# Layer 2: one conditioning matrix per batch, summed on the chip, in place of a base product and a low-rank pair

### What is the reference?

```python
def _L2_cond_ref(x, w, W_base, b_base, As, Bs):
    R = 16
    ALPHA = 32.0
    SCALING = ALPHA / R
    out = jnp.einsum('btc,oc->bto', x, W_base) + b_base
    h = jnp.einsum('btc,erc->bter', x, As)
    lora = jnp.einsum('bter,eor,be->bto', h, Bs, w)
    return out + lora * SCALING
...
x = x + _L2_ffn_ref(_L2_cond_ref(x, cond_8, ...), ...)
```

### What was edited?

The weights are laid out so that the low-rank factor `A` can be the stationary operand. For each batch VectorE and ScalarE scale `B` by the batch's expert weights and split it in two parts; TensorE multiplies `A` with it (two `mm3` of 256 columns); VectorE adds the base matrix in PSUM; ScalarE and VectorE split the sum in two parts. The conditioning of the batch is then four `mm3` of 512 columns. Before, it was two for `A`, four for the base, a scaled rounding of the result of `A`, and two for `B`. ScalarE also copies the unsplit `B` and base matrix aside when the weights arrive. For batch 0 the sum is made before its rows are transposed; for batch `b + 1` its pieces are placed in the steps 0 to 2 of batch `b`.

```diff
-            def low_rank_and_base(b):
+            def effective_sum(b):
+                pe.wait_ge(*w_ready(0, C_L2 + 1))
+                pe.wait_ge(*eff_dve(b, 1))
+                for k in range(KD):
+                    mm = mm3(B(b % 2, 0)[:, D * k:D * k + D], *part2(0, k), B_hi, B_lo, True, True)
+                mm.then_inc(eff_sum.sem, 1)
+
+            def cond2(b):
                 u = b % 2
-                pe.wait_ge(*w_ready(0, CHUNKS))
+                pe.wait_ge(*eff_dve(b, 2 + KD))
                 pe.wait_ge(*x2_lo(b, 1))
-                for k in range(KD):
-                    mm = mm3(B(u, 2)[:], *part2(0, k), x_hi[u][:, k, :], x_lo[u][:, k, :], k == 0, k == KD - 1)
-                mm.then_inc(hA_ready.sem, 1)
                 for m in range(KD):
                     for k in range(KD):
-                        mm3(B(u, m)[:], *part2(2 + k, m), x_hi[u][:, k, :], x_lo[u][:, k, :], k == 0, False)
-
-            def low_rank_back(b):
-                u = b % 2
-                pe.wait_ge(*hA(b, 1))
-                for m in range(KD):
-                    mm3(B(u, m)[:], *part2(1, m), hid_hi[u][:, 0, :], hid_lo[u][:, 0, :], False,
-                        True).then_inc(l2c_ready.sem, 1)
+                        cols = slice(P * m, P * m + P)
+                        mm = mm3(B(u, m)[:], eff_hi[u][k][:, cols], eff_lo[u][k][:, cols], x_hi[u][:, k, :], x_lo[u][:, k, :],
+                                 k == 0, k == KD - 1)
+                    mm.then_inc(l2c_ready.sem, 1)
...
+            effective_sum(0)
             rows_transposed(0)
-            low_rank_and_base(0)
-            low_rank_back(0)
+            cond2(0)
             scores2(0)
...
                     if b + 1 < BATCH:
-                        if m == 2:
+                        if m == 1:
+                            effective_sum(b + 1)
+                        elif m == 2:
                             rows_transposed(b + 1)
                         elif m == 5:
-                            low_rank_and_base(b + 1)
-                        elif m == 6:
-                            low_rank_back(b + 1)
+                            cond2(b + 1)
...
+                if c >= 1:
+                    kept_f = B_f if c == 1 else base_f[:, D * (c - 2):D * (c - 2) + D]
+                    nc.scalar.activation(kept_f, raw[g % 2][:, 1024:1024 + D], ACT.Copy)
...
-            def low_rank_round(b):
...
+            def scaled_round(b):
+                if b == 0:
+                    act.wait_ge(*w_hi_act(0, ACT_SPLIT.index(C_L2 + 1) + 1))
+                    act.wait_ge(*er_scaled(0, 1))
+                else:
+                    act.wait_ge(*eff_sum(b - 1, 1))
+                nc.scalar.activation(B_hi, B_f, ACT.Identity, scale=cond_er[:, b:b + 1]).then_inc(eff_act.sem, 1)
+
+            def effective_round(b):
+                act.wait_ge(*eff_dve(b, 2))
+                for k in range(KD):
+                    nc.scalar.activation(eff_hi[b % 2][k], B(b % 2, 0)[:, D * k:D * k + D], ACT.Copy
+                                         ).then_inc(eff_act.sem, 1)
...
                     if b + 1 < BATCH:
-                        if m == 3:
+                        if m == 0:
+                            scaled_round(b + 1)
+                        elif m == 2:
+                            effective_round(b + 1)
+                        elif m == 3:
                             x2_round(b + 1)
-                        elif m == 5:
-                            low_rank_round(b + 1)
...
-            def low_rank_residue(b):
...
+            def scaled_residue(b):
+                dve.wait_ge(*eff_act(b, 1))
+                v.scalar_tensor_tensor(B_lo, B_f, cond_er[:, b:b + 1], B_hi.bitcast(F32), ALU.mult,
+                                       ALU.subtract).then_inc(eff_dve.sem, 1)
+
+            def effective_base(b):
+                dve.wait_ge(*eff_sum(b, 1))
+                v.tensor_tensor(B(b % 2, 0)[:], B(b % 2, 0)[:], base_f, ALU.add).then_inc(eff_dve.sem, 1)
+
+            def effective_residue(b):
+                dve.wait_ge(*eff_act(b, 1 + KD))
+                for k in range(KD):
+                    v.tensor_tensor(eff_lo[b % 2][k], B(b % 2, 0)[:, D * k:D * k + D], eff_hi[b % 2][k].bitcast(F32),
+                                    ALU.subtract).then_inc(eff_dve.sem, 1)
...
                     if m == 0 and b > 0:
                         add_ffn(b - 1)
-                    if m == 3 and b + 1 < BATCH:
-                        add_experts(b + 1)
+                    if b + 1 < BATCH:
+                        if m == 0:
+                            scaled_residue(b + 1)
+                        elif m == 1:
+                            effective_base(b + 1)
+                        elif m == 2:
+                            effective_residue(b + 1)
+                        elif m == 3:
+                            add_experts(b + 1)
...
-                        if b + 1 < BATCH:
-                            low_rank_residue(b + 1)
...
-    A_er = i["L2_cond_As"].reshape(COND * RANK2, D).T
+    A_er = i["L2_cond_As"].reshape(COND * RANK2, D)
...
-    cond = np.split(side(cols(A_er), B_er, cols(i["L2_cond_W_base"].T)), 4, axis=1)
+    cond = np.split(side(A_er, B_er, cols(i["L2_cond_W_base"].T)), 4, axis=1)
```

More of the change, by code:

```diff
@@ L261, in build @@
         er_scaled = sig("er_scaled", 0)
-        hA, l2c_x = sig("hA", 1), sig("l2c_x", 2)
+        eff_dve, l2c_x = sig("eff_dve", 2 + KD), sig("l2c_x", 2)
         f2_ready, f2_gelu, f2_hi, f2_hid = (sig(n, 8) for n in ("f2_ready", "f2_gelu", "f2_hi", "f2_hid"))
@@ L296, in build @@
         rwT_sb, cwT_sb, wbc_sb = sig_thrice("rwT_sb", 2, "cwT_sb", 2, "wbc_sb", 1)
-        sh_up, hA_ready = sig_then("sh_up", 2, "hA_ready", 1)
-        sh_out, hA_hi = sig_then("sh_out", 2, "hA_hi", 1)
+        sh_up, eff_sum = sig_then("sh_up", 2, "eff_sum", 1)
+        sh_out, eff_act = sig_then("sh_out", 2, "eff_act", 1 + KD)
         up_ready, g3_ready = sig_then("up_ready", 8, "g3_ready", TILES3)
@@ L401, in build @@
         ysb = [F[i % 2][:, i // 2, :] for i in range(4)]
+        B_f, base_f = G[1][:, 3 * T:3 * T + D], G[0][:, 3 * T:3 * T + KD * D]
+        B_hi, B_lo = we_hi[:, 0:D], we_hi[:, D:2 * D]
+        eff_hi, eff_lo = ([[part[(C_L2 + KD * u + k) % W_SLOTS][:, CW2:CW2 + D] for k in range(KD)] for u in U]
+                          for part in (w_hi, w_lo))
         vrows = VW[:].rearrange("p a (r d) -> p (a r) d", d=D)
@@ L1664, in scores2_out @@
                 nc.scalar.activation(G[b % 2][:, 0:T], B(b % 2, 2)[:], ACT.Copy).then_inc(sc_sb.sem, 1)
+            scaled_round(0)
+            effective_round(0)
             x2_round(0)
-            low_rank_round(0)
             cond2_round(0)
@@ L2413, in add_ffn @@
                 dve.wait_ge(*x2_done(b, 1))
+            scaled_residue(0)
+            effective_base(0)
+            effective_residue(0)
             for t in range(NT):
@@ L2418, in _ @@
             x2_residue(0)
-            low_rank_residue(0)
             cond2_residue(0)
```

### What does the profiler show before the change?

One profiled execution on the slowest core, in us unless ns is written; L12 is line 12 of the kernel. 1 busy time (PEld: TensorE's weight loads), 2 busy tenths in 40 slices (PEclk: granted clock), 3 DMA queues, 4 the chain that ended last, 5 costly groups with the idle time before them and its releaser, 6 DMA issues.

```text
span 1465.3 us, 18770 instructions
## 1 busy us (share of the span) xinstructions
PE 1292.0 (88%) x6536; PEld 1093.1 (75%) x6536; DVE 1017.1 (69%) x1854; ACT 573.3 (39%) x960; POOL 628.9 (43%) x339
## 2 busy tenths in 40 slices
PE   5998999998992899838888999999899989996798
PEld 4898687897791799826677787877678777875687
DVE  8699777599662555546766433489748994799986
ACT  3401423303320688714445454434443344432242
POOL 4320115620015567573303462375445442565691
PEclk9899999899975899969999999999899999998799
DMA  6310002310007689851101647323213161232000
GB/s 193 145 37 15 29 19 82 132 29 1 0 15 254 206 274 315 264 172 43 44 0 35 223 169 250 127 73 126 111 50 109 50 244 65 73 122 101 0 1 29
DMA packets 45885, 154.96 MB, mean 106 GB/s; under 512 B 6992, under 2 KB 7776, under 8 KB 45664
## 3 DMA queue, kind: packets, MB, share of 16 engines
q1 hardware_dynamic: 38848, 136.08, 27.7%
q0 software_dynamic: 4608, 12.59, 2.6%
q10 hardware_dynamic: 2336, 5.11, 0.9%
HBM read 120.98 MB, written 32.77 MB: 105 GB/s over the span
## 4 chain that ended last, share of the span: by engine, by line
PE 57%; DVE 22%; issue 9%; POOL 5%; ACT 4%; DMA 2%; SPq 1%; DVEq 0%; ACTq 0%; POOLq 0%
PE bank L442 17%; PE bank L446 16%; PE bank L445 16%; DVE G L498 3%; DVE bank L2472 3%; DVE acc L2496 2%; DVE F L2496 2%; POOL w_lo L679 1%; POOL VW L498 1%; PE bank L1056 1%; PE bank L1228 1%; POOL xs L687 1%; PE bank L1373 1%; DVE acc L2628 1%; PE bank L928 1%
## 5 line engine op out<-in xcount | busy, mean ns | idle before, releaser
L442 PE MATMUL bank<-x_hi,w_hi 128*128 128x512 f32 (+1 forms) x560 | 218.6, 390 | 27.9 <-POOL w_lo L725 6.3
L445 PE MATMUL bank<-x_lo,w_hi 128*128 128x512 f32 (+1 forms) x560 | 212.6, 380 | 0.0
L446 PE MATMUL bank<-x_hi,w_lo 128*128 128x512 f32 (+1 forms) x560 | 212.2, 379 | 0.0
L725 POOL TENSOR_TENSOR w_lo<-raw,w_hi 128x1024 fp32r<-128x1024 f32 x36 | 89.4, 2482 | 196.1 <-ACT w_hi L1718 181.9
L442 PE MATMUL bank<-hid_hi,w_hi 128*128 128x512 f32 x328 | 133.3, 406 | 22.6 <-DVE hid_lo L2427 12.3
L442 PEld LDWEIGHTS bank<-x_hi,w_hi 128*128 128x128 f32 x560 | 110.2, 197 | 54.5 <-issue 18.5
L1819 ACT ACTIVATE hid_hi<-bank 128x512 fp32r<-128x512 f32 x96 | 57.6, 600 | 215.1 <-DVE bank L2472 215.1
L445 PE MATMUL bank<-hid_lo,w_hi 128*128 128x512 f32 x328 | 131.2, 400 | 0.0
L446 PE MATMUL bank<-hid_hi,w_lo 128*128 128x512 f32 x328 | 130.8, 399 | 0.0
L446 PEld LDWEIGHTS bank<-x_hi,w_lo 128*128 128x128 f32 x560 | 109.7, 196 | 19.2
L445 PEld LDWEIGHTS bank<-x_lo,w_hi 128*128 128x128 f32 x560 | 110.2, 197 | 17.8
(11 more groups left out here) (468 smaller groups left out, 3537.1 us busy)
## 6 DMA issues: line engine op xcount, KB each, us to landing
raw<-in_skill SPq DMA_DIRECT2D x32, 768.0 KB
raw<-in_l1e SPq DMA_DIRECT2D x20, 513.0 KB
base<-xs SPq DMA_DIRECT2D x38, 256.0 KB, 4.4
ys<-F SPq DMA_DIRECT2D x38, 256.0 KB, 4.8
VW<-in_l1e SPq DMA_DIRECT2D x18, 513.0 KB, 5.3
w_hi<-kept SPq DMA_DIRECT2D x12, 768.0 KB, 4.3
w_lo<-kept SPq DMA_DIRECT2D x12, 768.0 KB, 6.1
raw<-in_l0c SPq DMA_DIRECT2D x12, 512.0 KB
```

What stands on the lines that cost most here:

```text
L442: i = nc.tensor.matmul(out, sh, mh, start=first, stop=False)
L445: nc.tensor.matmul(out, sh, ml, start=False, stop=False)
L446: return nc.tensor.matmul(out, sl, mh, start=False, stop=last)
L725: nc.gpsimd.tensor_tensor(lo[:, UP3], src[:, UP3], hi[:, UP3].bitcast(F32), ALU.subtract).then_inc(w_up_ready.sem, 1)
```

### How long did it take before?

| what | value |
|---|---|
| median of three runs | 1460.94 us (1460.05 to 1464.66) |
| the profiled execution, its own time | 1467.98 us |
| span of its trace | 1465.3 us |
| TensorE matmul (PE), busy | 1292.0 us, 88% of the span, 6536 instructions |
| VectorE (DVE), busy | 1017.1 us, 69%, 1854 instructions |
| ScalarE (ACT), busy | 573.3 us, 39%, 960 instructions |
| GpSimd (POOL), busy | 628.9 us, 43%, 339 instructions |
| the chain that ended last | PE 57%, DVE 22%, issue 9%, POOL 5%, ACT 4%, DMA 2% |

### What was predicted before the run?

Layer 2 was taken as bound by TensorE in each batch's later steps and VectorE in the first; 10.9 us saved less 3.3 given back, net 7.5 off 1460.94, gave 1453.5 us, range 1449 to 1459.5.

### Faster or slower?

New time over old: 0.9941, so faster.

| | before | after |
|---|---|---|
| median | 1459.66 us (6 runs, 1458.51 to 1464.66) | 1450.61 us (6 runs, 1447.57 to 1453.58) |
| ratio to before, 95% interval | | 0.9941 (0.9919 to 0.9963) |
| span of the first trace | 1465.3 us | 1451.8 us |
| PE matmuls | 1292.0 us busy, 6536 | 1289.1 us busy, 6512 |

A forecast was written before the change was run, and what follows sets the result against it.

The forecast's parts named there:

- The main cause: Layer 2 conditioning: 12 of 24 matmuls of 512 columns go from each batch, about 10.9 us off the path.
- The tails: Later steps of batches 0, 1 and 2, TensorE without a gap: 2.7 us off each, at 0.23 us per matmul.
- The start: Exposed conditioning of batch 0, after its rows are gathered: 12 fewer matmuls take about 2.7 us off.
- The sum of batch 0: Made while TensorE waits for the gather of batch 0's rows; should cost nothing.
- The fronts: Steps 0 to 2, VectorE the limit: added work gives back 0.9 to 1.4 us per batch, 3.3 us in all.
- the removed low-rank rounding: VectorE in step 5, where it does not limit: 0.74 us of work taken away.
- The slow case: TensorE's standing at the sum not hidden: 5.0 us lost three times against 10.9 saved, about 1465 us; slower 0.10.

### Why was the prediction right?

**The main cause.** The forecast was 1453.5 us, 7.5 us less than before, from TensorE having 12 instead of 24 matmuls of 512 columns for each batch's conditioning. The medians show 9.05 us less, 1450.61 us. That this is the cause is shown: with the four products of each batch issued twice, so that 24 matmuls run again while everything else of the change stays, the time went back to 0.9997 (0.9978 to 1.0016) of the kernel before. With 12 matmuls taken out of the kernel before in another way, by leaving out the base product, it fell by 6.7 us (3.6 to 9.9).

**The tails, right.** The forecast took 2.7 us from each of three tails (from step 3 of a batch to step 0 of the next), most of which TensorE works through without a gap, at 0.23 us per matmul. They went from between 24.07 and 24.11 us to between 21.44 and 21.50 in two executions of each kernel, 2.6 us each and 7.9 in all; with the products issued twice they were back at 24.2.

**The start, right.** The forecast took 2.7 us from the exposed conditioning of batch 0. The start, from that conditioning to VectorE's part of step 0, went from 15.2 and 16.4 us to 12.5 and 13.6 in two executions each. The sum of batch 0 cost nothing, since it was made while rows were still being gathered: from the end of layer 1 to the start of this conditioning it took 28.9 us before and 28.3 after, in the first traces.

**The fronts, over-priced.** The forecast gave back 0.9 to 1.4 us per batch, 3.3 us in all, in the fronts (steps 0 to 3 of a batch), where VectorE got about 1.7 us more to do and TensorE six matmuls of 256 columns. The direction was right, and this term of the sum was too large. At full clock the fronts of batches 1 and 2 took 11.64 to 11.69 us without VectorE's work for the sum, but for one in which a GELU came late, and 12.24 to 12.36 with it; that of batch 0 took 8.82 us before and 9.55 after. So the sum cost 0.6 to 0.7 us in each, 2.0 in all. In batch 2 VectorE was busy for 1.65 us more (11.78 instead of 10.13), but the 1.10 us that it had stood for ScalarE's rounding ahead of step 3 were gone, and about 0.6 was left; the forecast had treated all of steps 0 to 2 as bound by VectorE. In batch 0 it was the matmuls that cost the time: with these six alone, and nothing of the sum on VectorE, the front took 9.53 us. In other executions of both kernels the clock fell in the fronts of batches 1 and 2, and they took 13.2 to 13.3 us with the sum and without it, so that it cost nothing to be seen. With 0 to 0.7 in the place of 1.1 the forecast's saving (10.9 less 3.3, which is 7.6 and was rounded to 7.5) would have been 8.8 to 10.9 us, and the measured 9.05 lies in that.

**What was missed, with no harm.** The forecast counted the removed low-rank rounding only as 0.74 us of VectorE off the path. It did more. With the base product alone taken out of the kernel before (the same 12 matmuls fewer, the low-rank pair kept), a tail took 22.25 us instead of the 21.45 of the change. The shorter product no longer covers the low-rank result's way through ScalarE and VectorE: in the tails the rounding held back ScalarE's table loads and with them a GELU, and in batch 0 TensorE stood 1.56 us for the result. Summing the matrix ahead removes that chain as well as the matmuls. In the three tails that is worth 2.4 us. In the layer the difference was 4 to 5 us (142.4 us with the base product left out, 137.5 to 138.6 under the change, 148.9 to 149.9 before it), but in that one execution TensorE ran the start at a mean granted clock of 0.58, so the share of the chain in the rest is not shown. The two are not separate gains: with 24 matmuls and no chain a tail took 24.2 us, as with both.

**The slow case, refuted.** The strongest way to a slower kernel was TensorE standing at the sum with nothing to hide it, 5.0 us per batch with the added work. It did stand, 1.91 us in batch 1, but in the gap of 2.51 us in which it had waited for VectorE before.

**What stays open.** The layer's gain in four pairs of traces is 10.3 to 12.5 us, that of the medians 9.05 (5.4 to 11.8). The layers around it are the same program and moved by several us from one execution to the next; whether the change costs something in them is not shown. The price of the sum in each front rests on the one or two executions in which the clock stayed up there; why it fell in the others is open too.

### What carries over to other kernels?

Before pricing an added operation, look at the idle time in front of the next operation of the same engine: work put ahead of a wait is paid only as far as it is longer than the wait, as here, where 1.65 us of work ahead of a wait of 1.10 us cost 0.6. When a product is to be shortened, ask what its matmuls were covering: here the same 12 matmuls were worth 1.8 us in a tail with the side chain left in, and 2.6 us with the chain gone. And cut a trace at instructions that both versions have: the stretches then show which part is the same to 0.06 us in every execution of a kernel (the tails) and which moves by itself by 0.6 to 4.9 us (the fronts, steps 0 to 3 of a batch), which one pair of traces cannot tell.

### What did the runs show of the hardware?

TensorE's granted clock fell to half in some fronts (steps 0 to 3 of a batch) after TensorE had stood there for 1.8 to 2.6 us, and it did so in some executions and not in others of the same kernel. In the fronts of batches 1 and 2 the mean clock was 1.00 in both and then 0.87 in both for the kernel before, and just so for the kernel after. Over the eight traces of all the runs it fell in six of the eight such fronts in which TensorE had no matmuls of 256 columns to do, and in three of the eight in which it had; these are too few to call that an effect. At full clock the matmuls of 512 columns lay 0.23 us apart, at half 0.43; 0.43 is the 1.2 GHz and 0.23 the 2.4 GHz level of the clock. One such fall made a front up to 1.6 us longer (11.65 and 13.26 us before), and with the sum in it about 0.9 us (12.36 and 13.30 us).

The Trainium skill, "TensorE: Matmul & The Clock Gate", section "What's actually happening", tables two states of the clock, 1.2 and 2.4 GHz, and says that one kernel shows another number of slow matmuls from run to run. This case's traces agree on both: 0.43 and 0.23 us per matmul, and a mean clock of 0.90 and of 0.83 in the start of two executions of the kernel before. Its section "HAM oscillation — how this bites in real kernels" tells of a kernel in which a wait for a DMA between two bursts of matmuls lets the clock fall, so that the next burst starts at half clock. The fronts agree only in part: after their waits of 1.8 to 2.6 us the clock fell in some executions only, and of the nine falls three show in the first matmul after the wait and six came 0.5 to 1.3 us later. In the second execution of the kernel before, the first matmuls after a wait of 2.52 us still lay 0.23 us apart, and the clock fell 1.2 us after the wait.

Also unexpected: in one execution ScalarE's GELU started 3.4 us after the end of the matmuls that it needed, by their records (672.38 and 675.76 us), and in the next execution of the same kernel it did not. What held it is not shown.
